# Loading the tokens of the first adapter whole and assembling its tiles on Pool

## What was changed

The inputs are laid out otherwise on the host: x transposed, with channels in partitions; the down weights of a role and behind them the up weights in one row; the squares of layer 1, three of them transposed, and the vectors in the form in which the kernel uses them. The kernel loads all of x (1 MB) and all three roles' weights of the first adapter. Pool assembles each tile of the first adapter from four column blocks of x, whose places it reads into registers, and so the transposes of tokens and of squares and their copies go. In Pool's order all six plain tiles stand before the first deviation. ScalarE picks the weights of the first four passes out of the loaded ones; the later passes, and the other adapters, fetch down and up weights with one DMA each. Part of the sort of the leftovers moves from VectorE to Pool, and the one-hot matrices of the plain tiles are a broadcast column. The tiles of the first adapter take four banks in turn in place of three. The second folded square, the late biases, and the tables of the mixed tiles move to later steps. The diff, cut to its core:

```diff
-LOAD_BANKS = (2, 2, 1, 2, 1, 2, 1, 2)
+COPIED = 4
...
-        ("warm", 10), ("fold_transpose", 0), ("fold_transpose", 1), ("warm", 3), ("order",), ("pick_vecs",),
-        ("fold_transpose", 2), ("spread",), ("fold", 0, 0), ("first_hot",), ("fold", 0, 1), ("fold_low", 0),
-        ("fold", 1, 0), ("chunk_vecs",), ("vectors",), ("sort_rest",), ("load", 0, 0), ("fold", 1, 1),
-        ("load", 0, 1), ("fold_low", 1), ("down", 0, 0), ("down", 0, 1), ("load", 0, 2), ("sort_codes",),
-        ("up", 0, 0), ("up", 0, 1), ("center", 0, 0), ("load", 0, 3), ("rest",), ("down", 0, 2), ("load", 0, 6),
-        ("down", 0, 3), ("center", 0, 1), ("up", 0, 2), ("late_biases",), ("turn", 0, 0), ("center", 0, 2),
-        ("up", 0, 3), ("load", 0, 7), ("seq_vecs",), ("turn", 0, 1), ("weights", 0, 0), ("center", 0, 3),
-        ("load", 0, 4), ("down", 0, 6), ("down", 0, 7), ("turn", 0, 2), ("up", 0, 6), ("up", 0, 7), ("turn", 0, 3),
-        ("center", 0, 6), ("split", 0, 0), ("load", 0, 5), ("down", 0, 4), ("center", 0, 7), ("token_tables",),
-        ("turn", 0, 6), ("down", 0, 5), ("project", 0, 0), ("weights", 0, 1), ("turn", 0, 7), ("up", 0, 4),
-        ("project", 0, 1), ("split", 1, 0), ("center", 0, 4), ("up", 0, 5), ("turn", 0, 4),
-        ("center", 0, 5), ("scores", 0), ("values", 0, 0), ("probs", 0), ("values", 0, 1), ("turn", 0, 5),
+        ("warm", 9), ("spread",), ("fold", 0, 0), ("sort_left",), ("fold", 0, 1), ("order",), ("load", 0, 0),
+        ("first_downs", 0), ("pick_vecs",), ("first_hot",), ("warm", 1), ("chunk_vecs",), ("warm", 5), ("load", 0, 1),
+        ("first_downs", 1), ("first_ups", 0), ("sort_rest",), ("fold_low", 0), ("load", 0, 2), ("load", 0, 3),
+        ("load", 0, 6), ("load", 0, 7), ("down", 0, 0), ("first_downs", 2), ("first_ups", 1), ("down", 0, 1), ("up", 0, 0),
+        ("first_downs", 3), ("first_ups", 2), ("down", 0, 2), ("up", 0, 1), ("center", 0, 0), ("rest",), ("first_ups", 3),
+        ("down", 0, 3), ("up", 0, 2), ("center", 0, 1), ("turn", 0, 0), ("up", 0, 3), ("load", 0, 4), ("center", 0, 2),
+        ("down", 0, 6), ("turn", 0, 1), ("load", 0, 5), ("center", 0, 3), ("down", 0, 7), ("turn", 0, 2), ("up", 0, 6),
+        ("seq_vecs",), ("turn", 0, 3), ("weights", 0, 0), ("up", 0, 7), ("center", 0, 6), ("split", 0, 0), ("fold", 1, 0),
+        ("down", 0, 4), ("center", 0, 7), ("turn", 0, 6), ("down", 0, 5), ("project", 0, 0), ("up", 0, 4), ("turn", 0, 7),
+        ("project", 0, 1), ("weights", 0, 1), ("split", 1, 0), ("center", 0, 4), ("up", 0, 5), ("fold", 1, 1), ("turn", 0, 4),
+        ("fold_low", 1),
+        ("center", 0, 5), ("late_biases",), ("scores", 0), ("values", 0, 0), ("probs", 0), ("values", 0, 1), ("turn", 0, 5),
         ("split", 1, 1), ("codes",), ("weights", 1), ("mix", 0), ("weights", 2), ("project", 1, 0), ("project", 1, 1),
         ("values", 1, 0), ("scores", 1), ("probs", 1), ("values", 1, 1), ("hidden", 0, 0), ("hidden", 0, 1),
-        ("hidden", 0, 2), ("hidden", 0, 3), ("hidden", 0, 4), ("weights", 3), ("mix", 1), ("hidden", 0, 5),
+        ("hidden", 0, 2), ("hidden", 0, 3), ("rows",), ("token_tables",), ("hidden", 0, 4), ("weights", 3), ("mix", 1), ("hidden", 0, 5),
         ("hidden", 0, 6), ("hidden", 0, 7), ("weights", 4), ("weights", 5), ("weights", 6), ("weights", 7), ("outer", 0, 0), ("hidden", 1, 0),
         ("hidden", 1, 1), ("hidden", 1, 2), ("hidden", 1, 3), ("hidden", 1, 4),
         ("hidden", 1, 5), ("hidden", 1, 6), ("hidden", 1, 7), ("outer", 1, 0), ("weights", 8), ("hidden", 2, 0),
@@ -178,14 +178,15 @@
...
+        x_all = place("x_all", [P, KD, N], F32, g_at)
+        w_all = [place(f"w_all{i}", [P, R, D], F32, g_at + 4 * KD * N + 4 * R * D * i) for i in range(2)]
+        vec_rows = place("vec_rows", [PER_ROLE * R, P], F32, g_at + 4 * KD * N + 4 * R * 2 * D)
...
+        x0 = [place(f"x0_{i}", [P, KD, P], F32) for i in range(TSLOTS)]
...
-                return 4 + place_of(0, c) % 3
+                return (4, 5, 6, 2)[place_of(0, c) % 4]
...
-            sp.dma_start(roles_i[:, :], a["itok_B_1_2"].partition_broadcast(P)).then_inc(ids_in, 16)
-            sp.dma_start(square("k"), a["L1_cond_Wk"].rearrange("(k p) n -> p k n", p=P)).then_inc(square_in["k"], 16)
-            sp.dma_start(role_col_i[:, 1:2], a["itok_B_17_1546"].rearrange("(b o) -> b o", o=1)).then_inc(codes_in, 16)
+            sp.dma_start(ids[:, :], a["ids"]).then_inc(ids_in, 16)
+            sp.wait_ge(bu_zero, 1)
+            sp.dma_start(bu_rows[0:2 * R, :, :], a["b_up"]).then_inc(bu_in, 16)
+            sp.dma_start(x_all[:, :, :], a["x"]).then_inc(x_all_in, 16)
+            for i in range(2):
+                sp.dma_start(w_all[i][:, :, :], a["adapters"][0][:, :, i * D:(i + 1) * D]
...
-            def fetch(layer, r, down, up, down_in, up_in):
-                sp.dma_start(down[:, :, :],
-                             a[down_w[layer]].rearrange("r (k p) n -> r p k n", p=P)[bass.ds(r, 1), :, :, :]
-                             .rearrange("r p k n -> (r p) k n")).then_inc(down_in, 16)
-                sp.dma_start(up[:, :],
-                             a[up_w[layer]][bass.ds(r, 1), :, :].rearrange("r p n -> (r p) n")).then_inc(up_in, 16)
+            def fetch(layer, r, w, w_in):
+                sp.dma_start(w[:, :], a["adapters"][(0, 2, 3).index(layer)][bass.ds(r, 1), :, :]
...
+            for n in range(COPIED, PASSES):
+                if passes_of(0)[n] == (MESSY[0], FULL):
+                    piece(0)
+                    for w in "vp":
+                        sp.dma_start(wT[w][:, :, :], square_from(w)).then_inc(square_in[w], 16)
...
-                take(1, rows_in_ready, 1)
-                pe.matmul(bank[1][:, 0:FULL], seat[:, :], rows_of[:, :], start=True, stop=True).then_inc(order_ps, 1)
+                pe.wait_ge(constants, 2)
+                take(2, seats_ready, 1)
+                pe.matmul(bank[2][:, 0:FULL * WB], row_spread[:, :], sorts[:, 0:FULL * WB],
+                          start=True, stop=True).then_inc(order_ps, 1)
...
-            def load(layer, c):
-                if layer:
-                    return
-                b = LOAD_BANKS[place_of(0, c)]
-                n = place_of(0, c)
-                take(b, xA_ready, n + 1)
-                pe.wait_ge(x_in[n], 16)
-                for m in range(KD):
-                    tr = pe.transpose(bank[b][:, m * P:(m + 1) * P], x_tok[n][:, m * P:(m + 1) * P], ident[:, :])
-                tr.then_inc(xT_ps, 1)
...
+                    if layer == 0:
+                        pe.wait_ge(x0_ready, i + 1)
+                        x, done = x0[i], downA_ps
+                    else:
+                        pe.wait_ge(xA_ready, c + 1)
+                        x, done = xA[i % XSLOTS], downA_ps
...
+                if c in MESSY:
+                    hot = hot_mixed[:, c - MESSY[0], :]
+                else:
+                    hot = hot_col[:, full_column(c):full_column(c) + 1].to_broadcast([P, P])
...
+            for w in "qk":
+                act.dma_start(wT[w][:, :, :], square_from(w)).then_inc(square_in[w], 16)
+            act.dma_start(vec_rows[:, :], a["vec_rows"][0:PER_ROLE * R, :]).then_inc(vectors_in, 16)
+            act.dma_start(vecs[:, :], a["vecs"]).then_inc(vecs_in, 16)
...
+            first_role = []
+
+            def first_part(n, i):
+
+                if n == 0:
+                    act.wait_ge(w_all_in[i], 16)
+                act.copy(wA[n][:, i * D:(i + 1) * D],
+                         w_all[i][:, bass.ds(first_role[n], 1), :].rearrange("p r n -> p (r n)")).then_inc(wA_in[n], 8)
+
+            def first_downs(n):
+
+                if n == 0:
+                    act.wait_ge(chunks_ready, 1)
+                    _, values = nc.values_load_multi_w_load_instructions(
+                        chunk_role_i[0:1, 0:COPIED], engines=[mybir.EngineType.Activation], min_val=0, max_val=R - 1,
+                        skip_runtime_bounds_check_because="VectorE makes these numbers of two comparisons")
+                    first_role.extend(values)
+                first_part(n, 0)
+
+            def first_ups(n):
+                first_part(n, 1)
 
...
+            def sort_left():
+
+                pool.wait_ge(bounds_ready, 1)
+                link(pool.tensor_tensor(taken[:, :], bounds[0:B, 1:R + 1], bounds[0:B, 0:R], ALU.subtract))
+                link(pool.tensor_scalar(taken[:, :], taken[:, :], -float(WB), None, ALU.mult))
+                link(pool.tensor_tensor(left[:, :], taken[:, :], counts[0:B, 0:R], ALU.add))
+                link(pool.tensor_scalar(big[:, :], left[:, :], float(WB), None, ALU.is_ge))
+                pool.tensor_tensor(left_big[:, :], left[:, :], big[:, :], ALU.mult)
+                pool.tensor_scalar(offset[:, 0:1], left[:, 1:2], big[:, 0:1], None, ALU.mult)
+                link(pool.tensor_scalar(left_last[:, :], left[:, 1:2], big[:, 2:3], None, ALU.mult))
```

(110 more changed lines are left out.)

310 lines of the change are left out of this document (103 added, 207 removed).

## The computation

```python
def adapter(role, x, W_down, b_down, W_up, b_up, gamma, beta):   # layers 0, 2, 3
    h = gelu(einsum('bsh,bhk->bsk', x, W_down[role]) + b_down[role][:, None, :])
    y = x + einsum('bsk,bkh->bsh', h, W_up[role]) + b_up[role][:, None, :]
    return layernorm(y) * gamma[role][:, None, :] + beta[role][:, None, :]

def layer1(x):
    q, k, v = x @ Wq, x @ Wk, x @ Wv
    a = softmax(einsum('btd,bTd->btT', q, k) * scale) @ v @ Wp + bp
    c = gelu(a @ cW1 + cb1) @ cW2 + cb2 + one_hot(codes)[:, None, :]
    m = gelu(concat([a, c]) @ mW1 + mb1) @ mW2 + mb2
    return clip(x + c + m, 0, 1)
```

## Where the time went without the edit

| | us |
|---|---|
| median of 3 runs | 196.28 |
| lowest, highest | 194.84, 196.86 |
| profiled execution: own time | 194.28 |
| profiled execution: span | 192.5 |
| TensorE busy | 183.5 (95%) |
| VectorE busy | 114.7 (60%) |
| ScalarE busy | 81.1 (42%) |
| Pool busy | 42.1 (22%) |

### Its profile

How to read it: one execution, slowest core, us unless ns; L and a number is a source line. 1 busy time by engine, 2 the same in 40 slices (tenths; PEclk the granted TensorE clock), 3 DMA queues, 4 the chain that set the end, 5 groups by cost and what they waited for, 6 DMA issues and landing times.

```text
span 192.5 us, 3157 instructions
## 1 busy us (share of the span) xinstructions
PE 183.5 (95%) x1031; PEld 158.0 (82%) x1031; DVE 114.7 (60%) x283; ACT 81.1 (42%) x164; POOL 42.1 (22%) x72
## 2 busy tenths in 40 slices
PE   7989999999999999999999999999999999999980
PEld 7857887979888888888888888888888989999850
DVE  2987998799658898450392622041442146558983
ACT  0643774643798206970144543003545333221340
POOL 8475667100000006000230000000110013226431
PEclk9999999999999999999999999999999999999998
DMA  3778589994301172000000070000100004432122
GB/s 103 237 218 278 166 263 262 275 306 152 109 3 60 51 239 88 0 3 0 0 0 3 0 218 0 0 0 5 55 0 0 3 0 116 125 118 78 33 61 77
DMA packets 18874, 17.83 MB, mean 93 GB/s; under 512 B 2145, under 2 KB 17322, under 8 KB 18858
## 3 DMA queue, kind: packets, MB, share of 16 engines
q1 hardware_dynamic: 17008, 14.79, 24.8%
q0 software_dynamic: 928, 2.11, 4.1%
q10 hardware_dynamic: 922, 0.73, 1.2%
HBM read 16.58 MB, written 1.05 MB: 92 GB/s over the span
## 4 chain that ended last, share of the span: by engine, by line
PE 82%; DVE 8%; DMA 4%; issue 2%; POOL 1%; ACT 0%; ACTq 0%; DVEq 0%
PE bank L640 21%; PE bank L641 20%; PE bank L642 20%; PE bank L752 5%; PE bank L768 5%; DMA stage<-in_L_cond_Wq 2%; PE bank L745 2%; PE bank L821 2%; DMA x_tok<-in_x,from_row_i 2%; PE bank L808 2%; PE bank L778 1%; DVE yA L1331 1%; PE bank L747 1%; DVE yB L1350 1%; DVE yB L1357 1%
## 5 line engine op out<-in xcount | busy, mean ns | idle before, releaser
L1412 DVE TENSOR_TENSOR g_l<-g_full,g_h 128x512 fp32r<-128x512 f32 x32 | 22.1, 692 | 38.9 <-ACT g_h L1037 38.8
L1034 ACT ACTIVATE g_full<-bank,vecs 128x512 f32<-128x512 f32 x32 | 22.1, 691 | 40.8 <-PE bank L642 39.8
L1524 POOL TENSOR_TENSOR mvA<-mvA,power 128x1 f32<-128x1 f32 x16 | 9.4, 588 | 70.2 <-DVE mvA L1267 70.1
L1037 ACT ACTIVATE g_h<-bank,vecs 128x512 fp32r<-128x512 f32 x32 | 21.9, 684 | 0.0
L1551 POOL TENSOR_TENSOR x1T<-x1T,cms_full 128x512 f32<-128x512 f32 x4 | 6.0, 1498 | 56.4 <-DVE cms_full L1427 56.4
L640 PE MATMUL bank<-g_h,mw_h 128*128 128x256 f32 (+1 forms) x48 | 16.0, 334 | 0.0
L642 PE MATMUL bank<-g_h,mw_l 128*128 128x256 f32 (+1 forms) x48 | 15.3, 318 | 0.0
L641 PE MATMUL bank<-g_l,mw_h 128*128 128x256 f32 (+1 forms) x48 | 15.3, 318 | 0.0
L640 PE MATMUL bank<-ao_h,mw_h 128*128 128x512 f32 x32 | 13.1, 411 | 0.0
L640 PE MATMUL bank<-ao_h,cw_h 128*128 128x512 f32 x32 | 12.5, 392 | 0.0
L642 PE MATMUL bank<-ao_h,mw_l 128*128 128x512 f32 x32 | 12.5, 391 | 0.0
(11 more groups left out here) (265 smaller groups left out, 441.8 us busy)
## 6 DMA issues: line engine op xcount, KB each, us to landing
stage<-in_L_cond_mW SPq DMA_DIRECT2D x6, 512.0 KB, 3.2
stage<-in_L_cond_cW SPq DMA_DIRECT2D x4, 512.0 KB, 6.7
wdA<-in_L_cond_W_down SPq DMA_DIRECT2D x14, 128.0 KB, 3.3
wuA<-in_L_cond_W_up SPq DMA_DIRECT2D x14, 128.0 KB, 3.3
wdB<-in_L_cond_W_down SPq DMA_DIRECT2D x12, 128.0 KB, 3.1
wuB<-in_L_cond_W_up SPq DMA_DIRECT2D x12, 128.0 KB, 3.0
wd_last<-in_L_cond_W_down SPq DMA_DIRECT2D x4, 128.0 KB, 2.2
wu_last<-in_L_cond_W_up SPq DMA_DIRECT2D x4, 128.0 KB, 2.1
```

The lines of the kernel that those rows point to most:

```text
L1034: act.activation(g_full[n % 2][:, 0:width], bank[b][:, 0:width], ACT.Gelu, bias=bias)
L1037: act.activation(g[0][:, j, 0:width], bank[b][:, 0:width], ACT.Gelu, bias=bias).then_inc(g_high, 1)
L1412: dve.tensor_tensor(g[1][:, j, 0:width], g_full[n % 2][:, 0:width], g[0][:, j, 0:width].bitcast(F32), ALU.subtract).then_inc(g_ready, 1)
L1524: pool.tensor_tensor(mv[:, k, 2:3], mv[:, k, 1:2], power[:, :], ALU.pow).then_inc(done, 1)
```

## Expected

The prediction took gathered tokens, then TensorE, to bound the first adapter: 2.5 us from an earlier start plus 2.9 from transposes, less about 1.8 for Pool's order, gave 196.3 - 3.6 = 192.7 us, range 189.8 to 196.2.

## On the chip

The edit saved 1.5% of the run time.

The changed kernel takes 192.06 us in the median of four runs (191.36 to 192.5), the kernel before, beside it on the same chip, 195.56 us (194.8 to 196.86): the ratio is 0.985, with an interval of 0.982 to 0.989, so the kernel is faster by about 1.5%, some 3 us. The execution that the profile after shows took 192.5 us, the slowest of its four, and the one of the profile before 194.28 us, less than any of the four beside it. So the two traces differ by only 1.8 us (spans 190.7 and 192.5), and places in them are compared by stretch. Executions over 1.5% above the fastest of their kernel count as slow and stand in no ratio; of the kernel that gathers x again these are three of six, the traced one among them.

What follows compares the result with a forecast made beforehand.

Steps and rivals of the forecast that it cites:

- the one it put first: First adapter: until 13.98 us TensorE waits for gathered tokens; the gather issued at 10.15 lands 3.69 us later.
- 1.8 from Pool's order: First adapter: Pool computes tile 0's deviation only after its tiles, near 19 us, giving back about 1.8 us.
- The first down product 2.5 us earlier, near 11.7: First adapter on TensorE: it begins once x, the weights and tile 0 are there, 2.5 us earlier.
- 2.9 us of transposes gone from a TensorE-bound stretch: First adapter: eight pairs at 0.41 us leave TensorE, 3.3 us, seven of them after 12 us, so 2.9 us.
- TensorE bounds the stretch once the tiles are there: After 13.98 us until the projection at 29.20: TensorE busy 3.94 of 4 us, VectorE close behind at 3.89.
- Pool needs 3.5 to 4.5 us for registers and 0.25 us a copy, ends its tiles near 19 us, and holds every deviation: First adapter: 24 register reads and 24 copies from about 8.7 us, a tile's copies 1.0; tile 3's deviation ready near 21.2.
- its way to 200 us: Strongest contrary case: register reads cost double, copies 0.5 us, tile 7 stands near 28 us, deviations wait; slower by over 1%: 0.10.
- The rest follows unchanged: From the projection, expected near 25.6 us, the remaining kernel is bound by TensorE and takes as long as before.

## Afterwards

### Why the prediction was right, and where it was right by luck

The forecast was 192.7 us in 189.8 to 196.2, faster by over 1% most likely; 192.06 us was measured, against 195.56 before. The main cause is the one it put first: the first product no longer waits for a gather. x, loaded whole, lands at 9.52 us; before, the gather that TensorE waited for landed at 13.84, and the first down product starts at 11.12 instead of 14.61, 3.49 us earlier. The run that tests this moved x's load behind the weights' loads: x landed 1.31 us later, the projection and the first outer product moved by 1.31 and 1.28 us, and the kernel took 193.66 us, a ratio of 0.994 instead of 0.985 to 0.986. So somewhat over half of the gain went with 1.3 us of x's landing. One rival to loading x whole stands untried: the gather at 13.84 was tile 1's. Tile 0's had landed at 11.84 and its transposed copy stood at 12.79, and TensorE idled 0.73 us for tile 1 because its order puts tile 1's transposes ahead of tile 0's product; a part of the lead might have been had by that order alone.

The sum in between was right only in its total. Forecast for the projection's start: 2.5 us from the first tile, plus 2.9 from transposes, less 1.8 from Pool's order, 3.6 in all. Measured: 3.49 at the first tile and 0.24 in the stretch behind it, 3.73 in all.

- *The first down product 2.5 us earlier, near 11.7.* Right in kind, 1 us too small; half a microsecond of that is the start itself (11.12), the rest that the forecast counted from 14.2 where the product before started at 14.61.
- *2.9 us of transposes gone from a TensorE-bound stretch.* The term that failed most, three times over. It took a pair's 0.41 us, the duration of one that TensorE had waited for; in a row of products a pair takes 0.22 us from one start to the next, already in the trace before, where a pair at 15.83 is followed at 16.05. It left out that the change puts half of the second fold into that stretch: six pairs, 1.3 us, went and four products, 0.9 us, came, and TensorE's busy time fell by 0.77 us. And the stretch was not free to shrink: with eight pairs put back the kernel took 192.16 us at a ratio of 0.9855, just that of the changed kernel measured again, and with 0.4 us of the fold taken out the stretch from Pool's first copy to the projection stayed at 15.78 us. The pair in the trace before:

```profile
15.83 0.38 PE L723 MATMUL bank<-ident,x_tok 128*128 128x128 f32 x2
16.05 1.10 PE L768 MATMUL bank<-wuA,hA 128*128 128x256 f32 x4
```

- *TensorE bounds the stretch once the tiles are there.* Before, it was busy 3.94 us of 4 in the stretch that the forecast read. In the changed kernel TensorE is busy 3.08 us of 4 between 16 and 20 us, because VectorE sorts out the leftover tokens between tile 0's centring (15.55) and tile 1's (17.95), and TensorE stands 0.80 us ahead of tile 1's transpose at 18.60. With that work moved ahead of the first down product the transpose starts at 17.40, it is 14.88 us from Pool's first copy to the projection instead of 15.78, and the kernel takes 191.47 us (ratio 0.981; 0.977 to 0.985, which overlaps the changed kernel's interval). With Pool's and two later orders changed as well it takes 190.88 us (0.978; 0.974 to 0.981), just clear of it. So most of what was saved on TensorE became a wait for VectorE.
- *Pool needs 3.5 to 4.5 us for registers and 0.25 us a copy, ends its tiles near 19 us, and holds every deviation.* Wrong in size. A copy took 0.19 us, the gaps for reads of registers 0.25 to 0.29 us, the six tiles stood at 14.97 and tile 0's deviation followed at once. The deviation was 2.5 us earlier than before instead of later. With two of Pool's tiles moved behind the first deviations the kernel took 192.2 us, ratio 0.986: the 1.8 us that the forecast took back for Pool's order are not there. The same holds for its way to 200 us. Something of the wait for Pool is real, but hidden behind VectorE: with the leftovers placed early, the same move of two tiles shortened the way from Pool's first copy to the projection from 14.88 to 14.21 us.
- *The rest follows unchanged.* It did not. From the projection to the first outer product the kernel before took 33.36 us, the changed one 35.20, and ten traces of it with other small edits, or none, 35.04 to 35.23. Of the 1.84 us, 0.85 lie before the scores, 0.71 before the first mix and 0.27 in front of the outer products. They go with work that the change moves behind the projection and that the forecast gave no price: half of the second fold, the late biases, the token rows. For the 0.85 us one reason can be read off the traces: VectorE now splits a block of weights between tile 4's statistics and its centring, where the kernel before did so ahead of the statistics and still waited 0.64 us for them. From the statistics to the centring it is 2.68 us now, and was 1.60. Rows of the changed kernel's timeline, with the centring 5.20 us behind the projection's start:

```profile
27.99 0.43 DVE L1210 BATCH_NORM_STATS2 statsA<-bank 128x6 f32<-128x256 f32 x1 [1.21 <-PE bank L721]
...
28.57 0.39 DVE L1201 CAST cw_h<-stage 128x512 fp32r<-128x512 f32 x1
28.99 0.69 DVE L1202 TENSOR_TENSOR cw_l<-stage,cw_h 128x512 fp32r<-128x512 f32 x1
...
30.67 0.54 DVE L1275 TENSOR_SCALAR yA<-bank,mvA 128x256 f32<-128x256 f32 x1
...
33.88 0.35 PE L614 MATMUL bank<-wvp_h,x_h 128*128 128x256 f32 x1 [0.33 <-DVE yA L1275]
```

and of the kernel before, where it is 4.35 us behind:

```profile
30.61 0.69 DVE L1258 TENSOR_TENSOR cw_l<-stage,cw_h 128x512 fp32r<-128x512 f32 x1
31.95 0.43 DVE L1266 BATCH_NORM_STATS2 statsA<-bank 128x6 f32<-128x256 f32 x1 [0.64 <-PE bank L768]
...
33.55 0.54 DVE L1331 TENSOR_SCALAR yA<-bank,mvA 128x256 f32<-128x256 f32 x1
```

That is argued from the traces, not tried. The fold by itself is not the reason: with half of its products left out the stretch before the scores stayed at 6.13 us, and TensorE waited 0.49 us for VectorE. But with TensorE busy 6.06 us of it (5.21 of 5.28 before), a better order on VectorE alone would not have given the 0.85 us back. The other two parts were tried: the biases moved behind the softmax took 0.59 us out ahead of the first mix and put 0.72 back behind it, so they cost their time in either place; the token rows moved behind the first outer product gave the 0.27 us back (12.71 us instead of 12.97).

So three errors met: the start was worth 1 us more, the stretch behind it 0.9 us less (two wrong terms, 2.9 and -1.8, stood for 0.24 us), and 1.8 us were lost later that no term named. By the traces alone that leaves 1.8 us, by the medians 3.5 us and by the ratio 2.9, and the difference is chance between executions: the traced one of the changed kernel was the slowest of its four, that of the kernel before faster than the four beside it. The forecast's 3.6 us came so near by luck. Of the change's smaller parts, adapter 1's weights loaded whole are worth about 0.6 us in the trace (fetched as before, TensorE waits 1.1 us for them, and the kernel takes 192.24 us), and a fourth bank for the tiles about 1.0 us in the trace (with three, 192.66 us); both are near the noise of the medians. How the gain would divide with x alone undone is open: with x gathered again and nearly all else kept, the kernel took 202.0 to 204.6 us in the executions that the ratio of 1.042 takes, and its gathers, which ran beside the loads that the change had moved there, landed up to 6.34 us after their issue.

### What to carry to other kernels

Before time that leaves the busiest engine is counted as gained, look at which engine answers next in that stretch: VectorE stood at 3.89 us of 4 beside TensorE's 3.94, and its order took what the transposes had freed; moving its side work ahead of the first tile brought about 1 us more by the ratios (0.981 against 0.986), and with two other moves 1.5 us (190.88 us, ratio 0.978). Pool's order showed its 0.7 us only once VectorE's was out of the way. List also what a change moves into the stretches behind it. Take the cost of an instruction in a stream from the distance of its start to the next one's, never from the duration of one that stood alone. A lead won early is not a lead at the end: compare the stretches behind the change as well.

### What was unexpected of the hardware

- **The same load of x lands at very different times.** Issued at 2.25 us with the same loads around it, it took 5.86, 6.41, 6.88, 6.99, 7.00, 7.27, 7.49, 7.62 and 7.77 us in nine traced executions, and the first down product and the projection followed. One trace of each kernel therefore can't tell 1 us in this kernel; stretches counted from Pool's first copy can (15.77 to 15.78 us to the projection in five traces with this part of the order unchanged).
- **A wait can cost clock as well.** In the traced execution with two of Pool's tiles moved, where x landed late, TensorE had been busy 7.98 us of 9.30, then waited 1.71 us, and its granted clock was 0.50, the 1.2 GHz level, between 11 and 14 us and full again from 14.4; a pair of transposes took 0.69 us there instead of 0.44. Two of the six executions of that kernel had this lower mean clock (0.982) and took 193.72 and 193.78 us; the other four, at 0.992 to 0.997, took 191.90 to 192.37. The slowest executions with x loaded late (194.14 us) and with the biases later (193.43 us) also had 0.982 and 0.983, so the order isn't the cause. With x gathered, in its traced execution, TensorE had been busy 1.38 us of 4, and the granted clock was then 0.50 for 4 us. "TensorE: Matmul & The Clock Gate" of the Trainium skill (Part 1: The HAM clock gate) gives 1.2 GHz as the level after an idle time, and both traces agree.
- **Gathers beside more plain loads land late**: the first three landed 3.05, 3.69 and 4.08 us behind their issue in the kernel before (279 GB/s of all DMA from 12 to 16 us), and 5.14, 6.34 and 5.42 us with the changed kernel's loads beside them (350 GB/s).
- **Pool's small copies are cheap**: 128 by 64 elements of fp32 from a column read at run time took 0.19 us each.
